# Twenty-four more idle products on TensorE between the taps and the paced part of the load

### What does this kernel compute?

```python
def _gn(v, G=32, eps=1e-5):                       # group norm: 32 groups of 2 channels
    g = v.reshape(B_, G, C_ // G, H_, W_)
    m = jnp.mean(g, axis=(2, 3, 4), keepdims=True)
    s = jnp.var(g, axis=(2, 3, 4), keepdims=True)
    return ((g - m) / jnp.sqrt(s + eps)).reshape(v.shape)

def _L0_conv_ref(x, w1, b1, w2, b2, cweight):
    h = jnp.einsum('bchw,oc->bohw', x, w1) + b1[None, :, None, None]      # 64 -> 256
    h = jax.nn.gelu(h, approximate=False)
    y = jnp.einsum('bchw,oc->bohw', h, w2) + b2[None, :, None, None]      # 256 -> 64
    y = y.reshape(b, c, H // 4, 4, W // 4, 4).transpose(0, 2, 4, 3, 5, 1)
    yf = jnp.fft.rfft2(y, axes=(3, 4), norm='ortho')                      # 4x4 patches
    y = jnp.fft.irfft2(yf * w, s=(4, 4), axes=(3, 4), norm='ortho')
    return y.transpose(0, 5, 1, 3, 2, 4).reshape(b, c, H, W)

out = x + _L0_conv_ref(_gn(x), ...)
```

### What was edited?

24 more of the same idle products are put between the wait for the taps and the first paced wait. They are 48 matmuls and 48 weight loads in PE's program, 96 instructions. They write slot 0, as the paced ones behind them do. Nothing else is changed.

```diff
 IDLE = 2
+IDLE_EARLY = 24
 COUNTED = [c for c in range(CHUNKS) if TRIPLES[c] == HALF_CHUNK][-PACED:]
@@ the program of PE
             pe.wait_ge(wconv_ready, 1)
+            idle(IDLE_EARLY)
             for n, c in enumerate(COUNTED):
                 pe.wait_ge(counted, n + 1)
                 idle(IDLE_BEHIND.get(c, IDLE))
```

### What did one profiled run look like?

One profiled execution on the slowest core, in us unless ns is written; L12 is line 12 of the kernel. 1 busy time (PEld: TensorE's weight loads), 2 busy tenths in 40 slices (PEclk: granted clock), 3 DMA queues, 4 the chain that ended last, 5 costly groups with the idle time before them and its releaser, 6 DMA issues.

```text
span 299.1 us, 5047 instructions; the slowest of 8 cores (296.4 to 299.1 us)
## 1 busy us (share of the span) xinstructions
PE 249.5 (83%) x2048; PEld 127.6 (43%) x2048; DVE 195.5 (65%) x264; ACT 162.6 (54%) x187; POOL 99.0 (33%) x86
## 2 busy tenths in 40 slices
PE   0200058799999999999999999999999999999990
PEld 0000057665445554555445444444445545244460
DVE  0697987786645574556525577887797555588481
ACT  1300004485568655775565777776668556587730
POOL 0100000164123321332122355566667213445441
PEclk9999999999999999999999999999999999999997
DMA  7999999910000000000000068889888899865537
GB/s 198 318 347 340 351 335 320 315 50 1 2 0 0 2 0 2 0 0 2 1 2 0 7 205 262 251 267 285 261 261 260 209 295 321 303 233 213 213 121 267
DMA packets 13991, 51.00 MB, mean 171 GB/s; under 512 B 1552, under 2 KB 2064, under 8 KB 12048
## 3 DMA queue, kind: packets, MB, share of 16 engines
q1 hardware_dynamic: 13536, 50.06, 51.3%
q10 hardware_dynamic: 432, 0.62, 0.6%
HBM read 33.89 MB, written 16.78 MB: 169 GB/s over the span
## 4 chain that ended last, share of the span: by engine, by line
PE 74%; DMA 18%; DVE 3%; ACT 1%; issue 1%; SPq 0%; DVEq 0%
PE slots L715 38%; DMA image<-x 18%; PE slots L689 12%; PE slots L694 10%; PE slots L699 10%; PE slots L740 5%; DVE image L588 1%; ACT hid L427 1%; DVE stats L604 1%; SPq L325 0%; DVE sums L569 0%; DVE xl L551 0%; DVE image L578 0%; DVEq L151 0%; PE slots L767 0%
## 5 line engine op out<-in xcount | busy, mean ns | idle before, releaser
L427 ACT ACTIVATE hid<-slots,small 128x1024 f32<-128x1024 f32 x128 | 131.5, 1121 | 58.4 <-PE slots L699 58.4
L715 PE MATMUL slots<-hid,small 128*64 128x512 f32 x512 | 118.6, 600 | 0.0
L557 DVE STREAM_TRANSPOSE image<-slots 128x512 f32<-128x512 f32 x63 | 66.8, 1060 | 72.0 <-PE slots L715 72.0
L406 POOL TENSOR_SCALAR xh<-image,nmean 128x512 fp32r<-128x512 f32 x61 | 59.3, 977 | 90.9 <-PE slots L699 88.4
L551 DVE SCALAR_TENSOR_TENSOR xl<-image,nmean,xh 128x512 fp32r<-128x512 f32 x64 | 64.0, 1044 | 0.8 <-POOL xh L406 0.7
L715 PEld LDWEIGHTS slots<-hid,small 128*64 128x64 f32 x512 | 33.5, 136 | 69.7 <-issue 46.8
L689 PE MATMUL slots<-xh,w1h 64*128 64x512 f32 x256 | 53.5, 414 | 0.0
L694 PE MATMUL slots<-xh,w1l 64*128 64x512 f32 x256 | 50.4, 389 | 0.0
L699 PE MATMUL slots<-xl,w1h 64*128 64x512 f32 x256 | 50.3, 388 | 0.0
L604 DVE BATCH_NORM_STATS2 stats<-image 128x6 f32<-128x512 f32 x59 | 36.5, 681 | 15.0 <-DMA image<-x 14.9
L780 PE MATMUL slots<-wconv 128*128 128x128 f32 x110 | 18.0, 321 | 31.9 <-DVE stats L604 31.0
(11 more groups left out here) (41 smaller groups left out, 49.2 us busy)
## 6 DMA issues: line engine op xcount, KB each, us to landing
image<-x SPq DMA_DIRECT2D x15, 1024.0 KB, 12.2
sums<-xo SPq DMA_DIRECT2D x16, 512.0 KB, 6.5
out<-sums SPq DMA_DIRECT2D x16, 512.0 KB, 5.4
image<-xo SPq DMA_DIRECT2D x12, 384.0 KB, 11.4
out<-image SPq DMA_DIRECT2D x12, 384.0 KB, 3.2
image<-xo SPq DMA_DIRECT2D x4, 512.0 KB, 12.5
sums<-xo SPq DMA_DIRECT2D x4, 384.0 KB, 5.5
out<-sums SPq DMA_DIRECT2D x4, 384.0 KB, 4.2
```

The lines of the kernel that those rows point to most:

```text
L406: nc.gpsimd.tensor_scalar(xh[:, c % RING_X], image[:, c], nmean[:], 1.0, ALU.add, ALU.mult).then_inc(high_ready, 1)
L427: nc.scalar.activation(hid_of(u), h_of(u), ACT.Gelu, bias=b1[:, u % SETS:u % SETS + 1]).then_inc(gelu_done, 1)
L557: V.transpose(turned(c), y_of(c)).then_inc(transposed, 1)
L715: last = T.matmul(y[i * C:(i + 1) * C], w2[:, m], hid_of(u)[:, i], start=m == 0, stop=m == SETS - 1)
```

### How long did it take before?

| | before |
|---|---|
| time, median of 3 (lowest to highest) | 300.62 us (300.33 to 300.84) |
| the profiled execution: time / span of the slowest core | 300.95 / 299.1 us |
| spans of the 8 cores | 296.4 to 299.1 us |
| PE busy | 249.5 us, 83% |
| DVE / ACT / POOL busy | 195.5 / 162.6 / 99.0 us |
| chain that ended last | PE 74%, DMA 18%, DVE 3% |
| idle products (L780) | 110 matmul records, 18.0 us |
| DMA queue q8, kind instruction | 16 packets, 0.26 MB |

### What was expected?

The load of x was taken to bound the kernel where the change acts, with PE no part of it. The sum was 0 for the products and +0.7 us for the code fetch: 301.3 us, range 300.3 to 302.1.

### Faster or slower?

Slower: a run takes 0.52% more time than it did.

| | before | after |
|---|---|---|
| time, median (lowest to highest), 5 executions each | 300.33 us (299.76 to 300.84) | 301.97 us (301.52 to 302.27) |
| the profiled execution: time / span of the slowest core | 300.95 / 299.1 us | 302.27 / 300.5 us |
| mean granted TensorE clock, core by core, as the profile gives it | 0.991 to 0.997 | 0.957 to 0.967 |
| idle products (L780, now L781) | 110 records, 18.0 us | 158 records, 25.2 us |
| DMA queue q8, kind instruction | 16 packets | 17 packets |

The ratio is 1.0052, with a 95% interval of 1.0040 to 1.0064; the medians differ by 1.64 us.

The account below looks back on a forecast made before the run.

Parts of the forecast that it names:

- The step that the products themselves cost nothing: During the load of x: the 24 new products fit between 14 and about 23 us and delay nothing, 0 us.
- The step that the code packet moves into the load: PE's code packet, at 57 to 58 us behind the load, would be fetched near 49.5 us, with the queues full.
- Its term: At the load's last pieces: one engine's share lands up to 0.9 us later; 0.7 of 0.93 us taken, an estimate.
- the chain was to go through DVE and the last piece: End of the load: waits go through x's last piece, landing at 54.87 us, and DVE's last moments to the first batch.
- Later packets were said to come earlier harmlessly: After the load: later code fetches come earlier too, where PE was not seen to wait for code; no term in the sum.
- the last one even to free the final stores: Other side, at the end: load keeps its end, last fetch goes ahead of the final stores and frees them, 300.5 us.
- The clock behind 60 us: Behind 60 us PE is busy without a break; its clock, granted in full there already, was expected not to change.

### Why was the prediction right, and what it missed?

**The cause.** The change made the kernel 1.64 us slower (1.0052 of before, 1.0040 to 1.0064). PE's code arrives in packets of 16 KB on the same DMA engines as the data, one for each 250 or so of its matmuls and weight loads, and each took an engine 0.9 to 2.5 us. The 96 new instructions make the packets come earlier, and bring a 17th into the run. Two of these packets land in places that matter: the 17th in the final stores, where the time from the last product to the end grows by 0.68 us in the mean of the cores, and the first near the end of the load of x, where it struck the slowest core, whose moments came 1.20 us later than those of the slowest core before. The array's work, 7.3 us of it, costs nothing: the same work in 6 wide products, with 24 instructions, took 1.0006 of the time before, and the same number of instructions with almost no work lost as much or more (303.02 us in one execution).

**The tail, the larger part in the mean of the cores.** The 17th packet starts at 290.1 to 293.1 us, in the final stores, where before the last one was at 287.6 to 288.8 us, ahead of most of them. One engine alone is at work for 1.67 us at the end, 0.57 before, and the time from the last product to the end is 7.49 us against 6.81. Four kernels whose last packet started between 0.3 us ahead of the last product's start and 1.9 us behind it had tails of 7.49, 7.49, 7.66 and 7.84 us. Four whose last packet stood 1.2 to 2.5 us ahead of it had 6.58, 6.63, 6.81 and 6.92 us, and two of these had 17 packets as well, with PE programs 256 instructions longer than before. Core by core it goes by the place too, also within one kernel: in the 35 core traces whose last packet started less than 1.5 us ahead of the last product, or behind it, one engine was alone for 1.1 to 3.1 us at the end; in the 27 with the packet 1.6 to 2.5 us ahead, for 0.2 to 1.4 us, 0.4 in the mean. The trace does not name the engine of a packet, so that the lone engine is the one that carried the code is concluded from this. With 16 early products in place of 24 the packet was in the tail, the load was as before, and the mean span was 0.7 us longer, against 0.9 with the change; the time was 0.9 us longer by the means without two executions in which a single core stood out, and 1.2 by the medians of all, against 1.64.

**The load, the smaller part in the mean, the larger one on the slowest core of the profile.** The packet that came at 56.2 to 58.6 us, behind the landing of x, comes at 50.2 to 51.6 us with the change, and the moments are known 0.35 us later in the mean of the cores. That mean hides how it strikes. ACT waits for two pieces late in the load, which land 3.1 us apart in the mean before. In five kernels, 40 cores, they were never more than 3.6 us apart: before, with six wide products, with 64 products and with the instructions put behind the load, where no packet came between 50 and 56 us, and with 16 products, where it came at 52.2 to 55.3. In the three kernels whose packet came from 50.2 to 53.3 us they were 4.4 to 5.0 us apart on 8 of 24 cores: one with the change, six with small products in place of the 24, one with the change and 160 instructions behind the load. The packet of these eight started between 50.4 and 51.9 us. With the change it was core 0, the slowest of its execution, where the piece landed at 53.62 us, and where nearly all of the 1.4 us by which its span exceeds that of the slowest core before arose ahead of the first batch: 1.20 us, and 0.25 in the tail. What decides which core is struck was not found. By its mean alone the change's 0.35 us would not stand out: in the four kernels without a packet before 52 us the moments came at 57.94 to 58.30 us. So the load's part is shown by the late pieces of these eight cores, not by the mean; in the time it is what the tail leaves, 1.64 less 0.9 to 1.2, or 0.4 to 0.7 us, an estimate from those measurements.

**What was forecast.** The step that the products themselves cost nothing held. They were over at 22.4 us, and six products of four times the columns, with 24 instructions, took 1.0006 of the time before (0.9989 to 1.0024). The step that the code packet moves into the load, to near 49.5 us, held too: it came at 50.2 to 51.6. Its term was 0.7 us, for one engine's share of the last pieces; the moments came 0.35 us later in the mean of the cores and 1.2 on the slowest core against the slowest before. The way was not quite the forecast one either: the chain was to go through DVE and the last piece, and on core 0 it went through ACT and a piece ahead of it.

**What was missed.** The direction was right and 301.97 us lies in the range of 300.3 to 302.1, but only just: the sum had 0.7 us and 1.64 us was measured, so the width of the range did part of the work, and a step was wrong. Later packets were said to come earlier harmlessly, since PE was not seen to wait for code, and the last one even to free the final stores. PE never did wait: the middle is 230.99 us in both. But the packets use the engines of the data, and one more fitted in at the very end, which cost 0.68 us of the tail. A warning was in the page before: 16 packets for 4096 matmul and weight-load records is one for each 256, so 96 more instructions could bring the next one in. Where it sets in shows only in the runs: 24 more instructions did not bring it, 64 did. The clock behind 60 us was expected to stay as it was, and did (1.00 in both). During the load PE was at the lower level, 0.50 (1.2 GHz), when the paced products began, before as after (0.21 and 0.22 us a record); with the change the entries begin at 1.00 (2.4 GHz) during the early products, at 16.6 to 20.6 us, and it fell to 0.50 at 23.5 to 27.4 us, after they had ended and PE stood idle, and was back at 1.00 by 47 us.

The Trainium skill ("Runtime: NRT & Kernel Launch", section "Instruction fetch mechanics") states that an engine's code is refilled in blocks of 16 KiB, 256 instructions, through a DMA queue of its own, and calls the cost of crossing a block mostly hidden. The traces agree with the block: packets of 16,384 bytes, and on core 0 before 249 matmul and weight-load records from one to the next in the mean, 166 to 350 singly. They agree that PE doesn't wait, with the middle of 230.99 us in both. The cost isn't hidden where the DMA engines are what the kernel waits for, 0.68 us in the tail here, and there the measurement decides.

### What carries over to other kernels?

Count code as DMA traffic: a 16 KB packet for each 250 or so matmuls and weight loads of PE, whatever those instructions do. Before instructions are added ahead of a stretch that the DMA engines bound, read where the packets of kind instruction stand, and move them along: a packet in the last stores cost 0.7 us of the mean span here, and one near the end of the load delayed a piece by up to 1.9 us, on 8 of the 24 cores that had it there. The same array work in fewer, wider instructions left the packets out of both places, and took no time. And read such a loss on the slowest core as well as in the mean, since the time is that of the slowest.

### What did the runs show of the hardware?

- With a code packet in the final stores one DMA engine went on alone at 20 to 27 GB/s for 1.1 to 3.1 us, while the others had nothing left and took none of its share.
- A code packet came although PE had almost no product left to run: with the change the 17th started when 4172 to 4192 of the 4192 matmul and weight-load records had begun.
- The first packet came after 193 to 236 records in all kernels, so its time follows the instructions ahead of it, but not to the last one.
- Ahead of its first entry for the clock the profile prints 1.00. Before the change the first entry is at 43.6 to 46.7 us, and the products just ahead of it took as long (0.21 us) as those at a granted 0.50 with the change (0.22 us).
- With small products (32x32 by 32 columns) just ahead of the first batch, or 64 full ones early in the load, some cores got a clock of 0.54 to 0.86 over 4 us around the first batch, and the middle grew by up to 2.4 us; with 24 early products none did.
